# Recurrent stage begins with the first state's products; its weights are fetched and split in the hashed stage's last expert

## The edit

The first record, `r`, the state and the weights get places at the right end of the on-chip memory that both stages share. In the hashed stage's last expert SyncE fetches four units of the state's weights, the record, the state and `r`, and later the last two units; ScalarE and VectorE split the six units between their other work, and TensorE transposes the state. Some of the hashed stage's tiles move to the right side, the split of the piece of input weights goes from the end to the front of ScalarE's and VectorE's pass, and the stage no longer waits for its last store: GpSimd does, ahead of its first gather. The recurrent stage begins with the first state's products, and step 0's sums are ended by the input's products.

```diff
 # hashed stage, SyncE
+            def load_ahead(e):
+                if isinstance(e, int) and e == EH - 1:
+                    sp.dma_start(staged[:], ins["gate_w"][0:NST].rearrange("u p n -> p u n")).then_inc(S["u_in"], 16)
+                    sp.dma_start(first_rec[:], d["rec"][0]).then_inc(S["rec_in"], 16)
+                    for m in range(2):
+                        sp.wait_ge(S[f"tx{m}"], EH)
+                    sp.dma_start(first_c[:], ins["in_c"].partition_broadcast(P)).then_inc(S["c_in"], 16)
+                    sp.dma_start(first_r[:], d["r"][0]).then_inc(S["r_in"], 16)
+            def load_last_units(e):
+                if isinstance(e, int) and e == EH - 1:
+                    sp.wait_ge(S["u_lo"], UNITS - NST)
+                    sp.dma_start(staged[:, 0:UNITS - NST], ins["gate_w"][NST:UNITS].rearrange("u p n -> p u n")
+                                 ).then_inc(S["u_again_in"], 16)
             software_pipeline(sp, EH, [(0, load_w("w1", w1_raw)), (0, load_x(0)), (0, load_x(1)), (2, store(1)),
-                                       (0, load_w("w2", w2_raw)), (1, store(0)), (1, load_g)])
-            for m in range(2):
-                sp.wait_ge(S[f"o_out{m}"], 16 * EH)
+                                       (1, load_ahead), (0, load_w("w2", w2_raw)), (1, load_g), (1, load_last_units),
+                                       (1, store(0))])
+            sp.wait_ge(S["o_out0"], 16 * EH)
+            sp.wait_ge(S["rec_in"], 16)
+            sp.wait_ge(S["r_in"], 16)
 # hashed stage, ScalarE
+            def unit_hi(first, end):
+                def stage(e):
+                    if isinstance(e, int) and e == EH - 1:
+                        for n in range(first, end):
+                            if n < 2:
+                                act.wait_ge(S["u_in"], 16)
+                                act.wait_ge(S["w1_lo"], EH * DC)
+                            else:
+                                act.wait_ge(S["h_ps"], EH * NQ)
+                            if n >= NST:
+                                act.wait_ge(S["u_again_in"], 16)
+                            act.activation(u[:, n, 0], staged[:, n % NST], ACT.Copy).then_inc(S["u_hi"], 1)
+                return stage
+            def state_hi(e):
+                if isinstance(e, int) and e == EH - 1:
+                    act.wait_ge(S["c_turned"], 1)
+                    act.wait_ge(S["h_ps"], EH * NQ)
+                    act.activation(keep["c_hi"][:], tx_ps[0][:], ACT.Copy).then_inc(S["c_hi"], 1)
             software_pipeline(act, EH, [
-                (2, out(1)), (1, w2(0, 2)), (1, relu(0)), (1, w2(2, 3)), (1, relu(1)), (1, h_hi(0)), (1, w2(3, 4)),
-                (1, relu(2)), (1, h_hi(1)), (1, relu(3)), (1, h_hi(2)), (1, h_hi(3)), (0, x_hi_(0)), (0, x_hi_(1)),
-                (0, w1(0, 4)), (2, g_hi), (1, out(0))])
+                (2, g_hi), (2, out(1)), (1, w2(0, 2)), (1, relu(0)), (1, w2(2, 3)), (1, relu(1)), (1, h_hi(0)), (1, w2(3, 4)),
+                (1, unit_hi(0, 1)), (1, relu(2)), (1, h_hi(1)), (1, unit_hi(1, 2)), (1, relu(3)), (1, h_hi(2)),
+                (1, h_hi(3)), (1, unit_hi(2, 4)), (1, state_hi), (1, unit_hi(4, UNITS)), (0, x_hi_(0)), (0, x_hi_(1)),
+                (0, w1(0, 4)), (1, out(0))])
 # hashed stage, VectorE: unit_lo (u - high part) and state_lo at the matching places, g_lo moved to the front
 # hashed stage, TensorE
+            def turn_state(e):
+                if isinstance(e, int) and e == EH - 1:
+                    pe.wait_ge(S["c_in"], 16)
+                    pe.wait_ge(S["x_lo0"], EH)
+                    for k in range(DC):
+                        mm = pe.transpose(tx_ps[0][:, k], first_c[:, k * P:(k + 1) * P], ident[:])
+                    mm.then_inc(S["c_turned"], 1)
-                (1, up(0)), (1, up(1)), (1, up(2)), (1, up(3)), (0, turn_x(0)), (0, turn_x(1)), (1, down(0)),
+                (1, up(0)), (1, up(1)), (1, up(2)), (1, up(3)), (1, turn_state), (0, turn_x(0)), (0, turn_x(1)), (1, down(0)),
 # recurrent stage, SyncE: record, r, state and the six units are no longer loaded; biases and output weights are
-            load(0)
-            sp.dma_start(c[:], ins["in_c"].partition_broadcast(P)).then_inc(S["params_in"], 16)
-            sp.dma_start(staged, ins["gate_w"][0:NU].rearrange("u p n -> p u n")).then_inc(S["w_in"], 16)
 # recurrent stage, GpSimd
+            for m in range(2):
+                pool.wait_ge(H[f"o_out{m}"], 16 * EH)
             fetch(0)
 # recurrent stage, TensorE
+            def first_c_part():
+                for g in range(NG):
+                    for k in range(DC):
+                        product(pe, g_ps[0][g][:], (c_hi[:, k], c_lo[:, k]), (state_w(0, g, k), state_w(1, g, k)),
+                                k == 0, False)
             def c_part(i, n, turn):
-                pe.wait_ge(S["c_lo"], i + 1)
+                if isinstance(i, int) and i == 0:
+                    return
+                pe.wait_ge(S["c_lo"], i)
-            turn_c(0)
+            first_c_part()
             software_pipeline(pe, NB, [
                 (2, c_part), (1, x_part((0, 1))), (2, first_outputs), (2, lambda i, n, turn: turn_c(i + 1)),
```

More of the change, by code:

```diff
@@ L32 @@
 AHEAD_BYTES = 4 * D * 4
+UNITS = 6
+STATE_BYTES = (2 * D + 2 * UNITS * HS + 2 * D + D) * 4
 EPS = 1e-9
@@ L1548, in stage_hashed @@
         S = sems(nc, ctx, "s5_", "x_in0 x_in1 w1_in w2_in w1_hi w1_lo w2_hi w2_lo tx0 tx1 x_hi0 x_hi1 x_lo0 x_lo1 "
-                 "g_in g_hi g_lo h_ps pos relu h_hi h_lo mm2 o_ready0 o_ready1 o_out0 o_out1")
+                 "g_in g_hi g_lo h_ps pos relu h_hi h_lo mm2 o_ready0 o_ready1 ~o_out0 ~o_out1 "
+                 "rec_in r_in c_in c_turned c_hi u_in u_hi u_lo u_again_in")
+        keep["hashed"] = S
         ident = keep["ident"]
+        keep["rec"] = nc.alloc_sbuf_tensor("first_rec", [P, REC], I32, side="right")
+        at = nc.sbuf_top
+        ahead = lambda n, s, past, t=FP32: nc.alloc_sbuf_tensor_at("s6_" + n, s, t, offset=at - past * 4)
+        keep["c"] = ahead("c", [P, D], D)
+        keep["r"] = ahead("r", [P, D], 2 * D)
+        keep["u"] = ahead("u", [P, UNITS, 2, HS], 2 * D + 2 * UNITS * HS, FP32R)
+        keep["c_hi"] = ahead("c_hi", [P, DC, P], 3 * D + 2 * UNITS * HS, FP32R)
+        keep["c_lo"] = ahead("c_lo", [P, DC, P], 4 * D + 2 * UNITS * HS, FP32R)
+        u, first_c, first_r, first_rec = keep["u"], keep["c"], keep["r"], keep["rec"]
+        right = lambda n, s, t=FP32: ctx.enter_context(nc.sbuf_tensor("s5_" + n, s, t, side="right"))
         GP = 3 * DC * D // EH
@@ L1554, in stage_hashed @@
         part = lambda w, e: w[:].rearrange("p g k n -> p (g k n)")[:, bass.ds(e * GP, GP)]
-        w1_raw = sb("w1_raw", [P, DC, HS])
+        x = right("x", [P, 2, D])
+        w1_lo = right("w1_lo", [P, DC, HS], FP32R)
+        w1_hi = right("w1_hi", [P, DC, HS], FP32R)
+        w1_raw = right("w1_raw", [P, DC, HS])
+        x_hi = right("x_hi", [P, DC, CAP], FP32R)
+        o_1 = right("o_1", [P, D])
+        o_0 = sb("o_0", [P, D])
+        o_sb = [o_0, o_1]
+        NST = 4
+        staged = sb("staged", [P, NST, HS])
         w2_raw = sb("w2_raw", [P, DC, HS])
-        w1_hi = sb("w1_hi", [P, DC, HS], FP32R)
-        w1_lo = sb("w1_lo", [P, DC, HS], FP32R)
         w2_hi = sb("w2_hi", [P, DC, HS], FP32R)
         w2_lo = sb("w2_lo", [P, DC, HS], FP32R)
-        x = sb("x", [P, 2, D])
-        x_hi = sb("x_hi", [P, DC, CAP], FP32R)
         x_lo = sb("x_lo", [P, DC, CAP], FP32R)
@@ L1571, in stage_hashed @@
         rows = lambda m: slice(m * P, (m + 1) * P)
-        o_sb = sb("o_sb", [P, 2, D])
         h_ps = [ps(f"h_ps{q}", [P, 2, CAP]) for q in range(NQ)]
@@ L1596, in stage @@
                     sp.wait_ge(S[f"o_ready{m}"], e + 1)
-                    sp.dma_start(d["hash_out"][bass.ds(e * CAP + m * P, P)], o_sb[:, m]).then_inc(S[f"o_out{m}"], 16)
+                    sp.dma_start(d["hash_out"][bass.ds(e * CAP + m * P, P)], o_sb[m][:]).then_inc(S[f"o_out{m}"], 16)
                 return stage
+            def load_ahead(e):
[11 more added lines that the diff above has]
+                                 ).then_inc(S["u_again_in"], 16)
             def load_g(e):
@@ L1648, in stage @@
                     wait_for(act, S[f"o_out{m}"], e * 16)
-                    act.activation(o_sb[:, m], o_ps[m][:], ACT.Copy).then_inc(S[f"o_ready{m}"], 1)
+                    act.activation(o_sb[m][:], o_ps[m][:], ACT.Copy).then_inc(S[f"o_ready{m}"], 1)
                 return stage
+            def unit_hi(first, end):
[16 more added lines that the diff above has]
+                    act.activation(keep["c_hi"][:], tx_ps[0][:], ACT.Copy).then_inc(S["c_hi"], 1)
             w1 = lambda c0, c1: split_w("w1", w1_raw, w1_hi, "h_ps", NQ, c0, c1)
@@ L1692, in x_lo_, with unit_lo, stage, state_lo @@
                 return stage
+            def unit_lo(first, end):
+                def stage(e):
+                    if isinstance(e, int) and e == EH - 1:
```

(81 more changed lines are left out.)

## The program it belongs to

```python
# hashed experts (E = 16, each gets C = 256 rows of 512)
h = jnp.square(jax.nn.relu(jnp.einsum('ecd,edf->ecf', expert_in, w_key)))
expert_out = jnp.einsum('ecf,efd->ecd', h, w_value)
y = out_pad[slot]
x2 = jax.nn.sigmoid(jnp.einsum('btd,ed->bte', xr, w_recept)) * y

# recurrence over 32 blocks of 128 rows
c0 = jnp.broadcast_to(in_c, (batch, in_c.shape[0]))
def step(c, xt):
    ft = jax.nn.sigmoid(xt @ wf.T + c @ uf.T + bf)
    it = jax.nn.sigmoid(xt @ wi.T + c @ ui.T + bi)
    gt = jnp.tanh(xt @ wc.T + c @ uc.T + bc)
    return ft * c + it * gt
h = jnp.tanh(x @ wo.T + c_final @ uo.T + bo)
```

## The kernel as it stood

| what | value |
|---|---|
| median of three runs | 2596.1 us (2594.2 to 2601.68) |
| the profiled execution | 2597.59 us |
| its span | 2595.9 us |
| TensorE matmul busy | 2476.0 us, 95% |
| VectorE busy | 1141.7 us, 44% |
| ScalarE busy | 900.9 us, 35% |
| GpSimd busy | 555.3 us, 21% |

### One profiled run, no edit

One profiled execution on the slowest core, in us unless ns is written; L12 is line 12 of the kernel. 1 busy time (PEld: TensorE's weight loads), 2 busy tenths in 40 slices (PEclk: granted clock), 3 DMA queues, 4 the chain that ended last, 5 costly groups with the idle time before them and its releaser, 6 DMA issues. The chain is left out here.

```text
span 2595.9 us, 40713 instructions
## 1 busy us (share of the span) xinstructions
PE 2476.0 (95%) x12551; PEld 2058.9 (79%) x12553; DVE 1141.7 (44%) x1746; ACT 900.9 (35%) x1451; POOL 555.3 (21%) x498
## 2 busy tenths in 40 slices
PE   8999999998999599999999969999969999999999
PEld 4788888877888488888888859999958888888876
DVE  4655455432333144343434336666733323332356
ACT  2333333324555222222222236666632222222233
POOL 1100000002222166657656520000001111111000
PEclk9999999998999799999999989999989999999999
DMA  7699898877444643364344246666631111111035
GB/s 289 219 329 324 296 335 306 316 281 277 141 142 145 245 155 114 114 239 128 105 152 148 89 180 245 224 238 223 242 132 33 33 28 28 33 33 29 19 105 170
DMA packets 137648, 446.60 MB, mean 172 GB/s; under 512 B 30578, under 2 KB 33074, under 8 KB 118368
## 3 DMA queue, kind: packets, MB, share of 16 engines
q1 hardware_dynamic: 109904, 342.78, 37.5%
q0 software_dynamic: 18736, 60.80, 7.7%
q10 hardware_dynamic: 8928, 41.98, 4.2%
HBM read 541.93 MB, written 161.58 MB: 271 GB/s over the span
## 5 line engine op out<-in xcount | busy, mean ns | idle before, releaser
L93 PE MATMUL s_g<-wx_hi,s_x_hi 128*128 128x512 f32 x512 | 206.7, 404 | 6.6 <-DVE s_x_lo L1931 4.0
L95 PE MATMUL s_g<-wx_hi,s_x_lo 128*128 128x512 f32 x512 | 201.8, 394 | 0.0
L94 PE MATMUL s_g<-wx_lo,s_x_hi 128*128 128x512 f32 x512 | 201.2, 393 | 0.0
L1665 DVE TENSOR_TENSOR s_w_lo<-s_w_raw,s_w_hi 128x1024 fp32r<-128x1024 f32 x128 | 151.0, 1222 | 68.0 <-ACT s_w_hi L1617 66.4
L93 PE MATMUL s_g<-s_w_hi,s_c_hi 128*128 128x512 f32 x384 | 152.4, 397 | 0.0
L93 PE MATMUL s_h_ps<-s_x_hi,s_w_hi 128*128 128x256 f32 x512 | 145.8, 285 | 6.4 <-DVE s_w_lo L1665 6.4
L95 PE MATMUL s_g<-s_w_hi,s_c_lo 128*128 128x512 f32 x384 | 149.8, 390 | 0.0
L94 PE MATMUL s_g<-s_w_lo,s_c_hi 128*128 128x512 f32 x384 | 149.4, 389 | 0.0
L95 PE MATMUL s_h_ps<-s_x_hi,s_w_lo 128*128 128x256 f32 x512 | 145.6, 284 | 0.0
L94 PE MATMUL s_h_ps<-s_x_lo,s_w_hi 128*128 128x256 f32 x512 | 145.6, 284 | 0.0
L1832 POOL DMA_INDIRECT s_y<-mid_hash_out,s_rec x32 | 31.4, 982 | 484.9 <-DMA s_rec<-mid_rec 480.1
(11 more groups left out here) (355 smaller groups left out, 6850.3 us busy)
## 6 DMA issues: line engine op xcount, KB each, us to landing
s_half<-mid_w ACTq DMA_DIRECT2D x128, 2048.0 KB
s_w_raw<-in_w SPq DMA_DIRECT2D x64, 512.0 KB, 6.1
mid_w<-s_x_grp SPq DMA_DIRECT2D x32, 1024.0 KB, 5.3
mid_w<-s_pool_b SPq DMA_DIRECT2D x32, 1024.0 KB, 4.9
s_w_raw<-in_w1h SPq DMA_DIRECT2D x16, 2048.0 KB, 8.3
s_w_raw<-in_w2h SPq DMA_DIRECT2D x16, 2048.0 KB, 7.5
mid_routed<-s_o_sb SPq DMA_DIRECT2D x72, 256.0 KB, 2.4
s_w<-mid_rw SPq DMA_DIRECT2D x8, 2048.0 KB, 19.8
```

The lines of the kernel that those rows point to most:

```text
L93: pe.matmul(out, a_hi, w_hi, start=first, stop=False, skip_group_check=True)
L94: pe.matmul(out, a_hi, w_lo, start=False, stop=False, skip_group_check=True)
L95: return pe.matmul(out, a_lo, w_hi, start=False, stop=last, skip_group_check=True)
L1665: dve.tensor_tensor(lo[:, c], raw[:, c], hi[:, c], ALU.subtract).then_inc(S[name + "_lo"], 1)
```

## Expected

The prediction took the matrix engine's wait at the handover between hashed and recurrent stage as the limit where the change acts. From 2596.1 us, minus 19 of idle time and slow clock, plus 3 of costs, it forecast 2580 us, range 2574 to 2587.

## On the chip

Run time stayed within half a per cent, down by 0.46%.

| what | before | after |
|---|---|---|
| median | 2598.26 us (7 runs) | 2586.87 us (7 runs, 2582.44 to 2591.21) |
| ratio, 95% interval | | 0.9954 (0.9943 to 0.9966) |
| the profiled execution's span | 2595.9 us | 2585.0 us |
| TensorE matmul busy | 2476.0 us, 95% | 2475.7 us, 96% |
| VectorE busy | 1141.7 us | 1141.2 us |

The kernel is about 0.46% faster, 11.4 us by the medians; the seven runs before include the three of the median above.

A forecast was written before the change was run, and what follows sets the result against it.

The forecast's parts named there:

- TensorE waits at the boundary for a chain of loads, gather, sigmoid, multiply and split, about 23 us: Between hashed and recurrent stage: matrix engine waits about 23 us for loads issued after the boundary and the work behind them.
- The gather, no longer behind the weights, finishes under these products: Start of recurrent stage: with 4 MB of weights out of its queue, the gather finishes during the first state's 8.2 us of products.
- the prediction allowed 1 us for them: At the gather: perhaps 1 us of cost because it still shares the queues with biases and 1 MB of output weights.
- two holes of about 2.2 us each for splitting the first and the second input: Recurrent stage: about 2.2 us idle while the first input is transposed, copied and split; same-sized hole before second input's products.
- Idle time and slow clock fall from 25 us to 6, minus 19: At the stage boundary: idle time, slow clock included, falls from about 25 us to about 6, a gain of 19 us.
- The last expert costs 2 us (splits 1.5, transposes 0.5): Hashed stage's last expert: 1.5 us of stall from fetch and splits holding up relu quarters, 0.5 us for the state's transposes.
- Nothing else moves: Rest of the kernel: no other term entered the sum 2596.1 - 19 + 3 = 2580; not stated in so many words.

## Afterwards

### Why the prediction was right, and which term was too small

The main cause of the 11.4 us gained (2598.26 to 2586.87 us, ratio 0.9954) is the shorter handover between the hashed and the recurrent stage: 48.66 us before, 37.02 after, from the last down product to the second state's transposes, a point where both kernels have done the same work. It has two halves. With the first state's products put back at their old place and everything else as changed, the handover took 42.06 us and the kernel 2592.7: the earlier fetches and splits bring 6.6 us, the state's products at the front 5.0 more. The 6.6 come from the first multiply on GpSimd, which starts 12.6 us after the last down product instead of 19.0: before, it waited for the sigmoid of `r`, and ScalarE came to that only after the state's transposes, which had waited for the last of five loads.

- **TensorE waits at the boundary for a chain of loads, gather, sigmoid, multiply and split, about 23 us.** The size is right, and that the chain begins with loads; that the gather is part of it is not. The last down product starts at 1909.23 us, the first of the recurrent stage at 1932.74. In between, the multiply waited 12.43 us until the sigmoid of `r` had run at 1927.46, while the gather had landed near 1921.9. The sigmoid stood behind the state, and VectorE passed the state on only when the output bias, the last load that it waited for, had landed (1923.92). Whether it would have been enough to stop waiting for the biases there was not tried. After the change the first state's products start 2.0 us after the last down product, as forecast.
- **The gather, no longer behind the weights, finishes under these products.** This step failed. GpSimd waited 7.73 us for it and TensorE another 3.47 us for the multiply behind it. With 3 MB of the state's weights out of its way it took 8.6 us from issue to landing, against 7.0 before, so these weights were not what held it. Four broadcasts of 256 KB and 1 MB of output weights were issued beside it; the prediction allowed 1 us for them. With these fetches moved behind the first multiply the wait was 2.50 us, and the second gather, beside them instead, waited 9.15 us. The handover fell by 5.8 us to 31.19.
- **After that, two holes of about 2.2 us each for splitting the first and the second input.** Right: 2.07 and 2.16 us.
- **Idle time and slow clock fall from 25 us to 6, minus 19.** Too much by 7 us: the handover fell by 11.6. About 3.5 us of the difference is the wait for the late gather, and about 3.4 are the clock, which the prediction took to be back at the full level. It was at 0.50 from 1925 to 1930 us and averaged 0.66 from 1940 to 1945. Matmuls of 512 columns start 0.427 us apart at 1.2 GHz and 0.227 at 2.4; eight in the first stretch and nine in the second lose about 3.4 us. The Trainium skill, page "TensorE: Matmul & The Clock Gate", section "Wait — 56ns, not 53.3ns?", has 426.7 ns cold and 215.7 warm for this width. This trace agrees for the first; at full clock it shows 0.227 us, and the sums here use that.
- **The last expert costs 2 us (splits 1.5, transposes 0.5).** Close: 10.80 us from the last up to the last down product became 12.38, +1.6. The 2 MB fetch landed after 8.3 us, as long as a fetch of that size had taken before, and ScalarE waited 1.60 us for it. TensorE itself stood idle for 0.7 us, before a down product whose input's low part came late, and the state's four transposes took about 0.4. ScalarE's row, and TensorE's wait in the list of waits (total, times, longest):

```profile
1895.40 1.06 ACT L1698 ACTIVATE s_u<-s_staged 128x1024 fp32r<-128x1024 f32 x1 [1.60 <-DMA s_staged<-in_gate_w]
```

```profile
PE s_o_ps L95 <- DVE s_ht_lo L1739: 0.7, 1, 0.7
```

- **Nothing else moves.** Not so. The hashed stage, from its first to its last up product, became 3.7 us shorter (362.56 to 358.90). With the tile placement alone, on the kernel before, it became 359.0; at full clock the placement is worth 3.1 us, and the rest of the 3.7 lies at the head of the stage, where the clock came back at different times. So the total came out nearer to the forecast than the handover did: -16 forecast, -11.4 measured, and 2586.87 us is inside the range of 2574 to 2587 only just. That it is inside is luck: the 3.7 us were not foreseen, and without them the median would have been outside. Against that, the forecast started from the 2596.1 us of three runs, and seven runs of the same kernel gave 2598.26.

That the two groups of transfers together slow the gather is shown; which part of it does (broadcasts or weights) was not separated. The Trainium skill, page "DMA: Bandwidth & Descriptors", section "Queues, rings and completion order", says that each DMA engine takes turns between the queues that have work for it, packet by packet. The traces agree in so far as the gather is issued from GpSimd and the 2 MB from SyncE, and the gather that runs beside them is the slow one: the first in the changed kernel (waited for 7.73 us, the second 2.61), the second with the fetches moved (9.15, the first 2.50). The turns themselves no trace here shows.

### What to carry to other kernels

When work is moved ahead to fill a wait, ask what the first load of the new chain shares the DMA engines with: transfers that nobody needs soon belong behind it. Follow the chain to what it really waits for: here the gather stood in it by the program's order, but the multiply waited for a sigmoid that ScalarE reached late. Count also the waits that the moved work used to cover: a hole closed by moving work can open another where it stood. With the fetches of biases and output weights moved, the handover was 31.19 us; with a third of the state's products moved into the 2.16 us hole as well, it was 31.55. A gap's price includes the slow clock behind it, and it is read from the granted clock in windows behind each hole that is left.

### What the runs showed of the hardware

- A hole of 2.16 us was followed by a stretch at 1.2 GHz in one kernel and by none in another: in the changed kernel the clock averaged 0.66 from 1940 to 1945 us, after the hole that ends at 1939.28. With the biases and output weights fetched later, TensorE was at full clock from 1925 us on, through a hole of the same 2.16 us that ends at 1933.34. Both kernels had an earlier stretch at half clock (until about 1930 and 1925 us), and ran at full clock for some 6 us between it and the hole. The changed kernel had 3.47 us more of waiting before that; whether this decides is not shown. TensorE's windows with the later fetches (length, busy time, then granted clock, DMA share, GB/s):

```profile
1920.00:1925.00 5.00, 4.31 (x12) 0.66 0.63 234
1925.00:1930.00 5.00, 5.00 (x24) 1.00 0.48 192
1930.00:1935.00 5.00, 2.84 (x15) 1.00 0.29 60
1935.00:1940.00 5.00, 5.00 (x25) 1.00 0.16 47
```

- Tiles placed elsewhere, with the same instructions in the same order, made up products start 0.118 us apart instead of 0.120, and let TensorE do 2115 matmuls in 320 us instead of 2102. All five kernels with the new placement, the changed one among them, had 2115 or 2116, and took 345.5 us from the first down to the last up product, against 348.6. Which of the moved tiles does it was not tried.
- Six kernels with the same code ahead of the hashed stage reached its first up product between 1535.36 and 1542.26 us in the execution that was profiled, a spread of 7 us. Against it, differences of 2 to 3 us between medians of a few runs settle little.
- The gather of 256 KB, issued from GpSimd, was waited for 2.45 to 2.67 us where little ran beside it, and 7.7 to 9.4 us beside 2 MB from SyncE's queue.
